# Expert tiles: the next tile's transposes inside the product, and the gather ahead of the scatter

**Trace summary.** How to read it: one execution, slowest core, us unless ns; L and a number is a source line. 1 busy time by engine, 2 the same in 40 slices (tenths; PEclk the granted TensorE clock), 3 DMA queues, 4 the chain that set the end, 5 groups by cost and what they waited for, 6 DMA issues and landing times. The chain is left out here.

```text
span 3999.3 us, 67593 instructions
## 1 busy us (share of the span) xinstructions
PE 3168.4 (79%) x22809; PEld 1877.6 (47%) x22928; DVE 2424.4 (61%) x4946; ACT 1300.5 (33%) x2386; POOL 1633.8 (41%) x1613
## 2 busy tenths in 40 slices
PE   0445999899999918888888479999999465489898
PEld 0344555555555503333333246666665465344444
DVE  9554665555556578888888556666665745922122
ACT  0101443443444334455455433333332611011111
POOL 5896444444444304444444111111111012645555
PEclk6555998999999959999999789999999555589999
DMA  1001000000000030010010111111100365245454
GB/s 59 0 0 32 18 25 20 23 23 20 23 23 25 17 154 27 32 37 31 32 37 32 60 63 60 53 49 49 49 33 33 120 216 177 85 148 185 157 183 158
DMA packets 125839, 256.56 MB, mean 64 GB/s; under 512 B 21915, under 2 KB 42027, under 8 KB 122479
## 3 DMA queue, kind: packets, MB, share of 16 engines
q1 hardware_dynamic: 99960, 170.44, 12.4%
q0 software_dynamic: 25664, 82.99, 6.4%
HBM read 147.86 MB, written 100.27 MB: 62 GB/s over the span
## 5 line engine op out<-in xcount | busy, mean ns | idle before, releaser
L1085 POOL TENSOR_TENSOR ffn_val<-ffn_val,ffn_gate 128x512 f32<-128x512 f32 x192 | 252.9, 1326 | 402.3 <-DVE ffn_val L1205 402.1
L2579 PE MATMUL exp_ps<-expert_weights,exp_xT 128*128 x880 | 406.9, 606 | 8.6 <-issue 6.0
L2551 DVE SCALAR_TENSOR_TENSOR exp_result<-exp_ps,gates_of_places,exp_row_pair 128x512 f32<-128x512 f32 x110 | 82.6, 751 | 377.3 <-PE exp_ps L2579 377.3
L481 POOL TENSOR_TENSOR ssd_dA_steps<-ssd_dA,ssd_causal 128x2048 f32<-128x2048 f32 x48 | 187.8, 3912 | 260.4 <-DVE ssd_dA L619 260.4
L262 PE MATMUL tok_ps<-tok_Wa,tok_V 128*128 128x64 f32 x512 | 117.0, 423 | 214.3 <-POOL tok_Wa L243 207.0
L808 PEld LDWEIGHTS ssd_ps<-ssd_x_dt,ssd_mixing_matrix 64*64 64x64 f32 x6144 | 206.2, 137 | 165.8 <-issue 165.8
L1740 PE MATMUL att_ps<-att_x_parts,att_qkv_ternary 128*128 128x384 bf16 x1536 | 271.8, 328 | 2.8 <-DVE att_x_parts L1602 2.5
L2579 PEld LDWEIGHTS exp_ps<-expert_weights,exp_xT 128*128 128x128 f32 x880 | 159.6, 191 | 185.5 <-issue 183.3
L1251 PE MATMUL ffn_ps<-ffn_val_ternary,ffn_x_int_T 128*128 128x512 bf16 x756 | 200.2, 384 | 49.0 <-DVE ffn_val L1205 42.1
L2529 ACT ACTIVATE exp_xT<-exp_ps 128x512 f32<-128x512 f32 x110 | 65.7, 597 | 528.9 <-PE exp_ps L2567 528.9
L808 PE MATMUL ssd_ps<-ssd_x_dt,ssd_mixing_matrix 64*64 64x16 f32 x6144 | 234.1, 210 | 0.0
(11 more groups left out here) (392 smaller groups left out, 6992.5 us busy)
## 6 DMA issues: line engine op xcount, KB each, us to landing
h<-ssd_result SPq DMA_DIRECT2D x48, 256.0 KB, 2.1
ffn_h<-h SPq DMA_DIRECT2D x48, 256.0 KB, 2.7
h<-ffn_result SPq DMA_DIRECT2D x48, 256.0 KB, 2.0
att_h<-h SPq DMA_DIRECT2D x16, 768.0 KB, 6.5
att_h_again<-h SPq DMA_DIRECT2D x16, 768.0 KB, 5.4
first_rows<-att_result SPq DMA_DIRECT2D x48, 256.0 KB, 2.1
rt_h<-first_rows SPq DMA_DIRECT2D x48, 256.0 KB, 3.9
first_rows<-rt_xn SPq DMA_DIRECT2D x48, 256.0 KB, 2.0
```

What stands on the lines that cost most here:

```text
L481: pool.tensor_tensor(R[:, :, :], dA[:, p, :].unsqueeze(2).broadcast_to([P, HEADS, CH]), spread(u01[:, :], 1, HEADS), ALU.mult).then_inc(R_ ...
L1085: pool.tensor_tensor(vp[:, p, c], vp[:, p, c], gp[:, c], ALU.mult).then_inc(product_ready, 1)
L2579: last = pe.matmul(Y[s.slot()][:, :], xT[:, s.slot(0, 2), k, :], wall[:, k, bass.ds(e, 1), :].rearrange("p a n -> p (a n)"), start=(k == 0 ...
```

**Starting point.**

| what | us |
|---|---|
| time, median of 3 runs | 3999.83 (3982.23 to 4001.6) |
| the profiled execution | 4001.03, span 3999.3 |
| TensorE busy over the span | 3168.4 (79%) |
| expert stage: product matmuls (L2579), 880 | 406.9 busy, 606 ns each |
| expert stage: transposes (L2567), 440 | 68.1 busy, 278 ns each |
| expert stage: VectorE's results (L2551), 110 | 82.6 busy, 751 ns each |
| expert stage: copies on ScalarE (L2529), 110 | 65.7 busy, 597 ns each |

**Computes.**

```python
xt = x.reshape(-1, H)
logits = jnp.clip(xt @ gate_w.T, -50.0, 50.0)
top_w, top_idx = jax.lax.top_k(logits, TOP_K)
rw = jax.nn.softmax(top_w, axis=-1)
deltas = jax.nn.softmax(expert_atom_weights, axis=-1) @ atoms
weighted = deltas * jax.nn.sigmoid(importance)
rows = mask_idx // H
cols = mask_idx % H
vals = jnp.einsum('tk,tks->ts', rw, weighted[top_idx])
xg = xt[:, cols]
contrib = jax.ops.segment_sum((xg * vals).T, rows, num_segments=H)
out = xt @ W.T + contrib.T
```

**Change tried.** On TensorE the transposes of tile s+1 move from the start of the step to behind the second of the four steps of tile s's product. The register load of the expert number so becomes the first instruction of a step. On GpSimd a step issues the gather of tile s+3 first and then the scatter of tile s-1. At the turn between the halves the order stays as it was.

```diff
--- before.py
+++ after.py
@@ -2504,15 +2504,17 @@
                     .then_inc(stored[sl], 16)
 
             def step(s):
-                if s.live(-1):
+                if s.static and s.c == STILES:
                     scatter(s, -1)
-                if s.static and s.c == STILES:
                     for i in range(4):
                         pool.wait_ge(stored[i], 16 * len(range(i, STILES, 4)))
-                    for d in range(3):
+                    for d in range(4):
                         gather(s, d)
-                if s.live(3) and not (s.static and s.c < STILES <= s.c + 3):
-                    gather(s, 3)
+                else:
+                    if s.live(3) and not (s.static and s.c < STILES <= s.c + 3):
+                        gather(s, 3)
+                    if s.live(-1):
+                        scatter(s, -1)
             for d in range(3):
                 gather(s0, d)
             run_halves(pool, 0, ETILES + 1, U, step, STILES)
@@ -2569,8 +2571,6 @@
 
             def step(s):
                 turning = s.static and s.c == STILES - 1
-                if s.live(1) and not turning:
-                    transpose(s, 1)
                 e = pe.value_load(expert[0:1, bass.ds(s.t(), 1)], min_val=0, max_val=NE - 1)
                 pe.wait_ge(xT_copied, s.t(1))
                 if s.live(-4):
@@ -2579,6 +2579,8 @@
                     last = pe.matmul(Y[s.slot()][:, :], xT[:, s.slot(0, 2), k, :],
                                      wall[:, k, bass.ds(e, 1), :].rearrange("p a n -> p (a n)"),
                                      start=(k == 0), stop=(k == KB - 1))
+                    if k == 1 and s.live(1) and not turning:
+                        transpose(s, 1)
                 last.then_inc(y_in_psum, 1)
                 if turning:
                     transpose(s, 1)
```

**Effect.** The kernel now needs 0.68% less time.

The changed kernel takes 3968.72 us (median of 9 runs, 3959.14 to 3995.03), the kernel before 3999.83 us (9 runs, 3982.23 to 4004.29). The ratio is 0.9932, 95% interval 0.9913 to 0.995: some 27 us less, 20 to 35 by the interval.

What follows compares the result with a forecast made beforehand. TensorE was taken to set the pace in the expert stage, its work unchanged. Of 27 us lost (0.26 us over 104 periods), about 25 come back from 3999.83 us: 3975 us predicted, 3958 to 3996.

Steps and rivals of the forecast that it cites:

- what the late gather holds: Expert stage: a late gather holds the transposes (49 of 110 first weight loads), then nothing queued covers the register load.
- Where the excess sits: Expert tiles: the 0.26 us excess lies between transposes and product, 0.67 us instead of 0.44 in the next tile.
- The size: Expert stage: 0.26 us over 104 periods of both halves is 27 us, of which about 25 come back.
- loop ends: Expert stage: some of the 27 us is lost there, leaving about 25.
- The two orders as parts: Expert stage: the gather gets more time, issued ahead of the scatter and its rows wanted two steps later.
- The copy under the last two steps: Expert product: its last two steps, about 1.7 us, should cover the copy on ScalarE too.
- The rival way to a slower kernel: Split product: weight loads exposed at both switches, old gap stays, another added, 110 times 0.26 us, 4028 us; slower 0.06.
- The later scatter: GpSimd: scatter later by one gather's issue holds nothing, since its buffer is used again four tiles on.
- TensorE's wait for the first gather behind the turn: Between the halves of the expert stage: the turn stays as it was; no size given.

**Why the prediction was right, and where it missed.**

The prediction gave 3975 us in a range of 3958 to 3996, faster by over 0.5% the likeliest; 3968.72 us and a ratio of 0.9932 were measured.

Main cause. In the kernel before, TensorE's queue reached the load of the expert number into a register only after it had passed the wait for the next tile's gathered rows, and those rows landed shortly before the running product ended. By the trace the register load began a median of 0.15 us after the rows had landed (of the landings that the trace has) and of 0.51 us ahead of the next transposes, and where the product came late it was 0.85 to 1.25 us from the start of that load to the product's first weights. So the load and the steps behind it outlasted the 0.44 us of the transposes: a tile took 4.129 us on average where the work alone takes 3.873. (These are means of the 104 distances from one tile's transposes to the next inside the two halves, the steady tiles; the starts of the halves are left out.) It needs both conditions, the wait that ends late and the load behind it, and runs with one of them removed show it. With only the register load moved ahead of the transposes, 104 of the 110 first weight loads of a tile's transposes still waited for a gather, and a tile took 3.903 us (ratio to before 0.9926). With only the gather issued ahead of the scatter, the register load stayed where it was but began 1.35 us ahead of the transposes, and a tile took 3.873 us (0.9922). With only TensorE's program changed it was 3.873 us too (0.9931), and the whole change gives 3.873 us (0.9932). So moving the load alone brought 0.226 of the 0.257 us a tile, 23.5 us over 104 tiles. The 0.03 us that it left are gathers that hold the transposes in the shorter tiles of that run. Put in a second time, the load made the tile 4.350 us and the stage 25.5 us longer.

The step that was misread: what the late gather holds. The prediction said that it holds the transposes, and named the 49 tiles whose first weight load is put down to a gather. In the steady tiles of the kernel before the transposes were never held: in all 104 they began 3.54 to 3.58 us after the first weight load of the product ahead of them. Only the queue behind the wait was held. Of the 89 distances over 3.88 us, 44 start with transposes that are not put down to a gather, and the tiles without that mark hold 9.5 of the 26.7 us.

Where the excess sits. The prediction put all of the excess between the transposes and the product. This step missed by a third: the mean time from the start of the transposes to the product was 0.62 us, 0.18 above the 0.44 of a tight tile (one of 3.87 us), and the other 0.08 showed up in the product itself, which took 3.53 instead of 3.43 us to the next transposes in late tiles. In a tight tile the first weights of the product are loaded 0.11 us ahead of its first matmul (3529.54 and 3529.65), in a late one together with it (3537.61 and 3537.62). The sum was right because it was taken from the whole distance of tiles, not from that gap. The page "TensorE: Matmul & The Clock Gate" of the Trainium skill says in its section "Architectural detail: the array is 16× 32×32, not 1× 128×128" that TensorE's queue can pull weight loads ahead of matmuls in flight. The 0.11 us in tight tiles agree. In the late ones the weight load stood behind the register load, too late for that.

The size. 25 of 27 us were expected back, some lost at loop ends. In the steady tiles all of it came back: no distance of the 104 is over 3.88 us, which is 26.7 us. The loop ends gave a further 2.6 us of the stage's 29.3 instead of taking some: the first two distances of the two halves grew by 2.9 us in all, while the turn between the halves and the end of the stage, from the last transposes on, fell by 5.4. The medians differ by 31.1 us; they hold the run-to-run difference of earlier stages as well, 16.8 us between the two profiles alone. So how near the total came to the forecast says little; the stage's own 29.3 us against the 25 expected says more.

The two orders as parts. The change reorders GpSimd (the gather first) and TensorE (the transposes inside the product). The prediction added up what both give to the gather: issued earlier and wanted later. True, but it didn't say that either order alone suffices. Their gains of 0.8% and 0.7% alone don't add, as each removes a condition of the same loss.

The copy under the last two steps. The prediction let the last two steps of the product, about 1.7 us, cover ScalarE's copy of the transposed rows. They do: in the changed kernel the copy starts 0.64 or 0.71 us after the transposes in the steady tiles and takes 0.60, and TensorE waits for ScalarE only at the starts of the halves (0.8 us each). The rival way to a slower kernel, a product broken in the middle with a gap at each switch, did not come: the transposes take their 0.44 us inside the product as between two. The later scatter holds nothing, as no wait of VectorE for a stored result shows, and TensorE's wait for the first gather behind the turn stays (9.1 us before, 9.2 after).

**What to carry to other kernels.**

Put a register load on an engine's queue ahead of a wait that may end late, not behind it, or make the wait end early; here one of the two was enough, and the gains didn't add. Take the sum of what is lost from the distance of equal events (start to start) against the tightest one, since the idle time before a row shows only a part of it. A profile in which no matmul waits for a transfer in the steady tiles, as here, can still lose time to late transfers, by what the queue couldn't do while it waited. The register load itself stands in no timeline; asked for by its source line, the profile shows how long it lasts.

**What the runs showed of the hardware.**

```profile
...
L2574 PEldq TENSOR_LOAD <-expert_of_tile x110: 297/438/585, 3522.8 to 3984.1; - x110
...
```

The loss regulates itself. Gathers run ahead by tiles, so a long tile gives the next gathers more time: with two register loads the first of them began a median of 0.98 us ahead of the transposes, with one load 0.51. With two, 19 first weight loads were put down to a gather where one load had 49, and distances of 4.9 us stand beside ones of 3.87: doubling the load raised the mean by 0.22 us, not by the 0.65 us that the second load adds on the way to the product.
